# Row maxima of the first two score tiles: four products of 32 rows side by side, ahead of both tiles

### What does this kernel compute?

```python
sim = jnp.einsum('bhqd,bhfd->bhqf', q, k)
sim = sim - jax.lax.stop_gradient(jnp.max(sim, axis=-1, keepdims=True))
sim = jnp.where(kv_mask, sim, -jnp.inf)
alphas = jax.nn.softmax(sim, axis=-1)
out = jnp.einsum('bhqf,bhfd->bhqd', alphas, v)
```

### What does the change do?

In tiles 0 and 1 the products with `KR` leave the tiles. In their place four products of 32 rows each, two for each tile, run ahead of tile 0; they start the sums in PSUM to which the other products then add. A second constant `KR4` has a row of ones at partitions 0, 32, 64 and 96, and `join` writes each head's maxima twice, so that `QR` has them in those four rows. The wait for the copied values (`v_out`), which frees the second score tile, moves from between tiles 0 and 1 to ahead of the four products. Tiles 2 to 5 are as before.

```diff
+    KR4 = sb("KR4", [P, P], F32R)
...
-    PREP_POOL = 3 + 2 + 2
-    POOL_DONE = PREP_POOL + 3 + 2
+    PREP_POOL = 3 + 2 + 3
+    POOL_DONE = PREP_POOL + 3 + 2 + P // RW
...
+        nc.gpsimd.memset(KR4[:, :].bitcast(F32), 0.0).then_inc(pre_pool, 1)
...
+        for g in range(P // RW):
+            nc.gpsimd.memset(KR4[RW * g:RW * g + 1, :].bitcast(F32), 1.0).then_inc(pre_pool, 1)
...
-            nc.vector.tensor_tensor(nmw[:, :, :, 0], nm2[:, :, 0, :], nm2[:, :, 1, :], ALU.min).then_inc(joined, 1)
+            halves = [nm2[:, :, a, :].unsqueeze(3).broadcast_to([P, QT, 2, 2]) for a in range(2)]
+            nc.vector.tensor_tensor(nmw[:, :, :, 0:DH:RW], halves[0], halves[1], ALU.min).then_inc(joined, 1)
...
+        def subtract_rows(n):
+
+            for a in range(2):
+                for h in range(2):
+                    r = slice(DH * h + RW * a, DH * h + RW * a + RW)
+                    nc.tensor.matmul(psS[n + a][:, 512 * h:512 * h + S], KR4[r, :], QR[r, :], start=True, stop=False)
+
         def score_tile(u, par, n):
...
-            parts = [(KH[par][:, cols], QH[par]), (KH[par][:, cols], QL[par]), (KL[par][:, cols], QH[par]), (KR[:, :], QR)]
+            parts = [(KH[par][:, cols], QH[par]), (KH[par][:, cols], QL[par]), (KL[par][:, cols], QH[par])]
+            if n >= 2:
+                parts.append((KR[:, :], QR))
             for j, (k, q) in enumerate(parts):
                 for h in range(2):
                     r = slice(DH * h, DH * h + DH)
-                    last = nc.tensor.matmul(psS[n % 2][:, 512 * h:512 * h + S], k[r, :], q[r, :], start=j == 0,
+                    last = nc.tensor.matmul(psS[n % 2][:, 512 * h:512 * h + S], k[r, :], q[r, :], start=j == 0 and n >= 2,
                                             stop=j == len(parts) - 1)
...
             pe.wait_ge(rows_out, u + 1)
+
+            pe.wait_ge(v_out, u + 1)
+            subtract_rows(0)
             score_tile(u, par, 0)
-
-            pe.wait_ge(v_out, u + 1)
             score_tile(u, par, 1)
```

### What did one profiled run look like?

One profiled execution on the slowest core, in us unless ns is written; L12 is line 12 of the kernel. 1 busy time (PEld: TensorE's weight loads), 2 busy tenths in 40 slices (PEclk: granted clock), 3 DMA queues, 4 the chain that ended last, 5 costly groups with the idle time before them and its releaser, 6 DMA issues.

```text
span 376.2 us, 5741 instructions
## 1 busy us (share of the span) xinstructions
PE 351.3 (93%) x2105; PEld 212.9 (57%) x2105; DVE 257.5 (68%) x440; ACT 177.5 (47%) x224; POOL 214.0 (57%) x126
## 2 busy tenths in 40 slices
PE   0689999999999999999999999999999999799995
PEld 0367574747474747474747465656565554366551
DVE  5877885848484848484849494857576763578564
ACT  2247573727272727272737273636354654047320
POOL 3355979876676758584949494949493906100000
PEclk9999999999999999999999999999999999899999
DMA  6510000000000000000000000000000001500061
GB/s 174 174 34 16 7 16 14 17 28 2 28 2 28 2 28 5 24 9 21 9 21 12 19 16 14 16 14 14 2 14 2 7 2 50 186 2 0 32 205 49
DMA packets 13696, 12.32 MB, mean 33 GB/s; under 512 B 2260, under 2 KB 10952, under 8 KB 13672
## 3 DMA queue, kind: packets, MB, share of 16 engines
q1 hardware_dynamic: 13384, 11.92, 10.3%
q10 hardware_dynamic: 288, 0.07, 0.1%
HBM read 11.39 MB, written 0.59 MB: 32 GB/s over the span
## 4 chain that ended last, share of the span: by engine, by line
PE 82%; DVE 6%; ACT 5%; SPq 2%; DMA 2%; issue 1%; DVEq 0%
PE psS L979 21%; PE psX L989 21%; PE psX L953 6%; PE psS L946 6%; ACT PR L419 5%; PE psX L999 4%; PE psX L1018 3%; PE psS L923 3%; SPq L282 2%; PE psS L928 2%; PE psX L967 2%; DVE nm L649 2%; PE psX L910 1%; PE psS L989 1%; PE psX L912 1%
## 5 line engine op out<-in xcount | busy, mean ns | idle before, releaser
L353 POOL TENSOR_TENSOR SUM<-SUM,PR 128x1024 f32<-128x1024 f32 x62 | 147.2, 2374 | 5.8
L649 DVE TENSOR_REDUCE nm<-psX 128x2 f32<-128x672 f32 x128 | 104.6, 853 | 17.0 <-PE psX L953 15.8
L348 POOL TENSOR_TENSOR SUM<-PR 128x1024 f32<-128x1024 f32 x16 | 38.4, 2399 | 83.4 <-ACT PR L419 71.2
L989 PE MATMUL psX<-PR,V 128*64 128x512 f32 x360 | 83.2, 596 | 0.0
L419 ACT ACTIVATE PR<-psS,kbias 128x1024 f32<-128x1024 f32 x32 | 33.9, 1113 | 93.0 <-PE psS L979 92.9
L419 ACT ACTIVATE PR<-psS 128x1024 f32<-128x1024 f32 x64 | 65.5, 1027 | 12.5 <-PE psS L979 11.5
L629 DVE STREAM_TRANSPOSE dturn<-psX 128x512 f32<-128x512 f32 x15 | 10.8, 717 | 62.8 <-PE psX L999 62.8
L989 PEld LDWEIGHTS psX<-PR,V 128*64 128x64 f32 x360 | 24.6, 137 | 45.2 <-issue 45.2
L953 PE MATMUL psX<-KH,QH 64*128 64x336 f32 x256 | 41.5, 358 | 2.3 <-ACT KH L408 0.9
L979 PE MATMUL psS<-QH,KH 64*128 64x512 f32 x192 | 40.1, 413 | 2.2 <-ACT PR L419 0.2
L953 PEld LDWEIGHTS psX<-KH,QH 64*128 64x128 f32 x256 | 24.2, 186 | 27.0 <-issue 13.7
(11 more groups left out here) (183 smaller groups left out, 483.5 us busy)
## 6 DMA issues: line engine op xcount, KB each, us to landing
PR<-comb_rows SPq DMA_DIRECT2D x32, 128.0 KB, 2.9
wqk<-in_wqkv SPq DMA_DIRECT2D x16, 128.0 KB, 2.0
wv<-in_wqkv SPq DMA_DIRECT2D x16, 64.0 KB, 1.8
wop<-in_wo SPq DMA_DIRECT2D x16, 64.0 KB, 1.7
w1s<-in_w SPq DMA_DIRECT2D x1, 544.0 KB, 5.1
w3s<-in_w SPq DMA_DIRECT2D x1, 544.0 KB, 7.8
x_tok<-in_xt SPq DMA_DIRECT2D x2, 256.0 KB, 3.5
acc<-in_xT SPq DMA_DIRECT2D x1, 512.0 KB, 8.4
```

What stands on the lines that cost most here:

```text
L348: nc.gpsimd.tensor_tensor(s[:, :, :], pr[:, 0], pr[:, 1], ALU.add).then_inc(sum_step if tiles > 2 else sum_done, 1)
L353: nc.gpsimd.tensor_tensor(s[:, :, :], s[:, :, :], pr[:, t], ALU.add)\
L649: nc.vector.tensor_reduce(nm2[:, n // 2, n % 2, :], psX[n % 2][:, :].rearrange("p (h n) -> p h n", h=2)[:, :, 0:HALF], AX.X, ALU.max, nega ...
L989: last = nc.tensor.matmul(value_bank(u)[cols, :], V[par][:, j, cols], PR[par][:, j, h, :], start=j == 0, stop=j == KT - 1)
```

### How fast was the old version?

| | |
|---|---|
| time, median of 3 runs | 376.23 us (376.23 to 376.58) |
| time of the profiled execution | 377.92 us |
| span of the profiled execution | 376.2 us, mean granted TensorE clock 0.995 |
| busy: TensorE (PE) | 351.3 us, 93% |
| busy: VectorE (DVE) | 257.5 us, 68% |
| busy: GpSimd (POOL) | 214.0 us, 57% |
| busy: ScalarE (ACT) | 177.5 us, 47% |
| chain of waits that ended last | PE 82%, DVE 6%, ACT 5% |
| the same by line | L979 (score tiles) 21%, L989 (weighted values) 21%, L419 (exponentials) 5% |
| products of `QR` and `KR` at L979 | 192, 38.2 us busy, mean 391 ns of one |

### What was expected?

TensorE bounds the kernel, but not where the slot is saved, so that saving becomes wait. A delay of 0.12 us over 15 units, 1.8 us, was to give 377.9 us, range 376.0 to 380.2 us.

### Did it help?

Slower: a run takes 1.8% more time than it did.

The kernel became slower: 383.09 us (median, 381.91 to 385.86) beside 376.4 us for the kernel before in the same comparison, a ratio of 1.0182 with a 95% interval of 1.0123 to 1.0242. Two of the four runs of the kernel after, 381.91 and 382.48 us, had a mean granted clock of 0.996, the other two, 383.69 and 385.86 us, one of 0.991. The runs of the kernel before that list a clock had 0.995 to 1.000; whether the change lowers it is not shown.

A forecast was written before the change was run, and what follows sets the result against it.

The forecast's parts named there:

- The saved slot falls into a wait: In tile 1: up to 0.23 us of TensorE leaves each of 16 units, 3.7 us, but lengthens tile 2's wait.
- A delay of tile 0 reaches the end of the unit: Each delay ahead of the first exponential goes through it to tile 2 and on to the end of the unit.
- The four products overlap: Ahead of tile 0: the four 32-row products run as one slot, a condition of the faster case, 374.4 us.
- two conditions that the prediction named for a gain: Four products overlap as one slot, exponential's wait not holding tile 2 in most units: 374.4 us; faster had chance 0.14.
- the two more loads that the prediction counted ahead of tile 0: At the group of 32-row products: two loads added besides the turns, no separate size given.
- The join and the constants fit into waits: The join's few more elements and the added constants should fit into waits; no time was counted for them.
- The price of a turn: Between 64 and 32 rows: 0.1 us if nothing is hidden, none to 0.2 us for both, middle 0.12 us.

### Why was the prediction right in direction and wrong in size?

- **Main cause of the outcome.** A pair of 64-row products takes a slot of 0.23 us. Four 32-row products between 64-row products make TensorE change the row size of its products twice in each unit; such a change is called a turn here. At either turn the next products start late, and the load of their weights is not hidden behind earlier products but paid in the open; together the first exponential of a unit comes 0.41 us later (1.79 us after the first load instead of 1.38 us), and the unit, from its first exponential to that of the next, grows from 18.28 to 18.69 us. That is 5.9 us from the first unit to the last and 0.3 us ahead of it, of the 6.7 us by which the median rose (376.4 to 383.09 us). The rest is in the spread of the runs: the interval of the ratio, 1.0123 to 1.0242, is 4.6 to 9.1 us.
- **The saved slot falls into a wait: right.** The prediction said that finishing tile 1 earlier only lengthens the wait of tile 2 for the first exponential. With tile 1's subtraction left out of the kernel before, the time was 376.99 us, a ratio of 0.9993 (0.9970 to 1.0016), and the unit took 18.29 us.
- **A delay of tile 0 reaches the end of the unit: right.** With two 64-row pairs ahead of both tiles, one slot more in front of the first exponential and no change of row size, the unit grew by that slot, 0.24 us, and the time to a ratio of 1.0095 (1.0062 to 1.0128).
- **The four products overlap, one of two conditions that the prediction named for a gain: right**, and it did not help. Two 32-row products took 0.42 us up to the next load, four took 0.43 us; so the two more loads that the prediction counted ahead of tile 0 cost next to nothing.
- **The join and the constants fit into waits: right.** With all of the change but the 32-row products, the moved wait included, the ratio was 1.0001 (0.9977 to 1.0025).
- **The price of a turn: wrong, and this is the step that failed.** The prediction set 0.1 us for a turn that hides nothing, at most 0.2 us for both and 0.12 us as the middle, less than its own price for two turns, without a row for the difference. The runs show 0.41 us for both. The 0.1 us came from the turn from 128 to 64 rows in the kernel before. There it is 0.25 us from the start of the unhidden load to the next pair, where its 336 columns, at the pace of a 512-column slot of 0.23 us, would take 0.15 us. That is the price of the load alone. What comes ahead of the load was left out of the sum, though the trace before has it, in the products in front of that turn:

```profile
210.43 1.03 PE L999 MATMUL psX<-SUM,ones 128*64 128x512 f32 x4
211.29 1.03 PE L989 MATMUL psX<-PR,V 128*64 128x512 f32 x4
```

Four of these products take 0.86 us up to the next four (210.43 to 211.29), but 0.96 us up to the turn (211.29 to 212.25, where the load of 64 rows begins): 0.10 us more. The turn into the 32-row products in the kernel after has the same 0.10 us (0.35 us instead of 0.25 us from the scores for the maxima to the next products). So a turn costs a late start and an open load, about 0.1 us each, and two turns about 0.4 us. The idle time of the load at a turn is only a sign of it and not the price: it is 0.81 us at the turn in the kernel before, 0.16 and 0.24 us at the two new ones. That one turn costs about 0.2 us was shown with the group moved to a place where the row size changes anyway, so that one turn is added and not two: the unit took 18.50 us, and the ratio was 1.0083 (1.0057 to 1.0110). With 0.41 us a unit in the prediction's own sum, 15 units give 6.2 us and 382.4 us. (With its 1.8 us that sum gives 378.0 us, a tenth above the 377.9 us stated.)

The Trainium skill, "TensorEngine Tiling (Array Packing)", section "Tiling Modes", says that changing the tiling mode drains TensorE. The traces fit it: score-tile loads behind products of the same row size were made ahead where no other engine was waited for, while from 40 to 300 us, before and after, the first load behind each change of row size began only with its own products. The late start of about 0.10 us fits a drain; that the products in flight end in it is not shown by itself, as their ends are modelled.

### What carries over to other kernels?

Products of fewer rows side by side can save a slot only if the changes of row size that they add cost less. Price each added change by both its parts, the late start of the next products and a load in the open (0.2 us here, nearly the 0.23 us slot that it was to save). A place where the row size changes anyway halves the price: one change was added instead of two, and the ratio was 1.0083 instead of 1.0182. It was still a loss; no run here shows a place where such a group gains. Before counting a saved slot, look at what the engine does next: if it waits there for another engine, the slot is wait, and only what stands in front of that other engine's start counts. A load that begins only with its own products, behind products of another row size, marks such a change. Its idle time put down to "issue" does not measure it: loads behind products of the same row size show 0.28 to 0.29 us of it in the weighted values of the kernel before, where pairs of products follow each other every 0.43 us without a break.

### What did the runs show of the hardware that was not expected?

A change between 64 and 32 rows costs the same for two products as for four (0.42 and 0.43 us up to the next load), so the price is that of the change and not of the products. And the start of the program varies by itself: the same twelve products of the first `project_v` took 1.60 us in three of seven profiled executions, that of the kernel after among them, and 2.85 to 2.93 us in the other four, at a granted clock shown as 1.00 in all. This is why the spans of two executions (4.0 us apart) understate what the units show (5.9 us from the first to the last). What causes it is not shown.
